# Graph attention layer: softmax weights scaled before the product, denominators on VectorE, part of the split of h on GpSimd

**Trace summary.** One profiled execution on the slowest core, in us unless ns is written; L12 is line 12 of the kernel. 1 busy time (PEld: TensorE's weight loads), 2 busy tenths in 40 slices (PEclk: granted clock), 3 DMA queues, 4 the chain that ended last, 5 costly groups with the idle time before them and its releaser, 6 DMA issues.

```text
span 2275.6 us, 43639 instructions
## 1 busy us (share of the span) xinstructions
PE 2214.4 (97%) x15920; PEld 1119.4 (49%) x15920; DVE 1681.5 (74%) x3119; ACT 1163.9 (51%) x1841; POOL 372.0 (16%) x266
## 2 busy tenths in 40 slices
PE   5999999999999999999999999999999999999999
PEld 2555454544445444454545544454444544545554
DVE  6778767777677776777877778777777777777774
ACT  4555545455554555454554546555455544555453
POOL 0211112111122111121111211112111112111121
PEclk9999999999999999999999999999999999999999
DMA  3211112112122021221112211112111122111211
GB/s 102 75 47 47 66 67 75 61 34 70 62 75 71 25 70 62 75 75 43 52 62 70 75 53 42 66 66 75 62 39 65 61 75 74 47 49 61 71 38 38
DMA packets 57928, 138.98 MB, mean 61 GB/s; under 512 B 7776, under 2 KB 7776, under 8 KB 57696
## 3 DMA queue, kind: packets, MB, share of 16 engines
q1 hardware_dynamic: 57696, 135.82, 17.1%
HBM read 68.69 MB, written 67.11 MB: 60 GB/s over the span
## 4 chain that ended last, share of the span: by engine, by line
PE 91%; DVE 4%; issue 3%; ACT 1%; DMA 0%; SPq 0%; DVEq 0%; ACTq 0%; POOLq 0%; POOL 0%
PE acc L291 18%; PE acc L292 18%; PE acc L293 18%; PE vps L273 10%; PE vps L275 10%; PE vps L274 10%; PE small L303 4%; PE small L249 2%; PE r_ps L310 1%; DVE p L617 1%; PE b_ps L263 1%; DMA xs<-in_adj_dram 0%; DVE stats L524 0%; ACT leak L392 0%; DVE a_ps L606 0%
## 5 line engine op out<-in xcount | busy, mean ns | idle before, releaser
L291 PE MATMUL acc<-p_hi,v_hi 128*128 128x512 f16 x2048 | 776.7, 379 | 3.5 <-DVE p_lo L623 3.2
L292 PE MATMUL acc<-p_lo,v_hi 128*128 128x512 f16 x2048 | 776.8, 379 | 0.0
L293 PE MATMUL acc<-p_hi,v_lo 128*128 128x512 f16 x2048 | 776.6, 379 | 0.0
L731 POOL TENSOR_TENSOR res<-res,xs 128x512 f32<-128x512 f32 x256 | 366.4, 1431 | 1882.2 <-ACT res L411 1882.2
L411 ACT ACTIVATE res<-normed,bias_o,unscale_o 128x512 f32<-128x512 f32 x256 | 208.5, 814 | 494.9 <-DVE normed L650 494.9
L273 PE MATMUL vps<-wmT_hi,h_hi 128*128 128x512 f16 x1024 | 388.8, 380 | 1.8 <-DVE v_lo L636 1.8
L617 DVE SCALAR_TENSOR_TENSOR p<-a_ps,A_col,leak 128x512 f32<-128x512 f32 x512 | 359.9, 746 | 40.5 <-ACT leak L392 40.5
L274 PE MATMUL vps<-wmT_lo,h_hi 128*128 128x512 f16 x1024 | 388.6, 379 | 0.0
L275 PE MATMUL vps<-wmT_hi,h_lo 128*128 128x512 f16 x1024 | 388.6, 379 | 0.0
L623 DVE SCALAR_TENSOR_TENSOR p_lo<-p,p_hi 128x512 f16<-128x512 f32 x512 | 333.1, 694 | 0.5 <-ACT p_hi L400 0.4
L400 ACT ACTIVATE p_hi<-p 128x512 f16<-128x512 f32 x512 | 305.0, 627 | 53.1 <-DVE p L617 52.2
(11 more groups left out here) (70 smaller groups left out, 1566.0 us busy)
## 6 DMA issues: line engine op xcount, KB each, us to landing
xs<-in_x_dram SPq DMA_DIRECT2D x128, 512.0 KB, 3.8
out_dram<-res SPq DMA_DIRECT2D x256, 256.0 KB, 2.2
xs<-in_adj_dram SPq DMA_DIRECT2D x1, 1024.0 KB, 10.4
res<-in_L_gnn_wq_dram SPq DMA_DIRECT2D x1, 256.0 KB, 6.8
res<-in_L_gnn_wk_dram SPq DMA_DIRECT2D x1, 256.0 KB, 7.5
wqk_col<-in_L_gnn_wq_dram SPq DMA_DIRECT2D x1, 2.0 KB, 7.3
wqk_col<-in_L_gnn_wk_dram SPq DMA_DIRECT2D x1, 2.0 KB, 7.4
bias_o<-in_L_gnn_bm_dram SPq DMA_DIRECT2D x1, 2.0 KB, 7.6
```

What stands on the lines that cost most here:

```text
L291: pe.matmul(ps[:, :], v_hi[:, nt, cols], p_hi[:, hf, nt, :], start=(nt == 0), stop=False)
L292: pe.matmul(ps[:, :], v_hi[:, nt, cols], p_lo[:, hf, nt, :], start=False, stop=False)
L293: mm = pe.matmul(ps[:, :], v_lo[:, nt, cols], p_hi[:, hf, nt, :], start=False, stop=(nt == NT - 1))
L731: pool.tensor_tensor(res[:, k, :], res[:, k, :], xs[:, b[1], ot, hf * HALF:(hf + 1) * HALF], ALU.add).then_inc(s_add, 1)
```

**Starting point.**

| what | value |
|---|---|
| time, median of 3 runs | 2275.55 us |
| profiled execution, own time | 2277.32 us |
| span of its profile | 2275.6 us |
| TensorE matmul busy | 2214.4 us (97%) |
| VectorE busy | 1681.5 us (74%) |
| ScalarE busy | 1163.9 us (51%) |
| GpSimd busy | 372.0 us (16%), mean 1431 ns for one add of 128x512 |
| granted TensorE clock | 0.998 |
| DMA | 138.98 MB, mean 61 GB/s |
| chain of waits | TensorE 91%, VectorE 4%, issue 3%, ScalarE 1% |

**Computes.**

```python
# x (32, 512, 1024), wm = adj (512, 512)
h = maximum(layernorm(x, axis=-1), 0)
q = einsum('c,bcn->bn', wq, h); k = einsum('c,bcn->bn', wk, h)
scores = leaky_relu(q[:, None, :] + k[:, :, None], 0.01)
att = softmax(scores, axis=-1)
agg = einsum('bcn,bmn->bcm', h, att)
out = x + relu(einsum('oc,bcm->bom', wm, agg) + bm[None, :, None])
```

**Modification.** The softmax weights are divided by their denominators before they are split, through two rows (`ab_row`) that hold the scaled exponentials. The denominators come from VectorE operations that take rows written to DRAM and read back on all partitions, and the scaled columns go through DRAM in the same way. Layer norm, q and k are made two batches ahead, the softmax rows one batch ahead. `x` has one buffer for its normalisation and is loaded a second time into `res` for the residual; `h32` is made on ScalarE and its lower half is taken on GpSimd; the weights live in a ring of three PSUM banks; ScalarE reads a finished unit straight from PSUM. The core of the diff:

```diff
@@ SyncE @@
+            def write_den_rows(b):
+                sp.wait_ge(s_exp, cnt(b, 2, 1))
+                    sp.dma_start(den_dram.rearrange("r p t -> p r t"), cols[:, b[1], 0:2, :]).then_inc(s_dw, 16)
+            def load_den_rows(b):
+                sp.wait_ge(s_dw, cnt(b, 16, 16))
+                sp.dma_start(den_row[:, :, :].rearrange("p r n -> p (r n)"),
+                             den_dram.rearrange("r p t -> (r p t)").partition_broadcast(P)).then_inc(s_dr, 16)
+            def write_ab_rows(b):
+                sp.wait_ge(s_dn, cnt(b, D_OPS, D_OPS))
+                    sp.dma_start(ab_dram.rearrange("r t p -> p r t"), ab_col[:, :, :]).then_inc(s_aw, 16)
+            def load_ab_rows(b):
+                sp.wait_ge(s_aw, cnt(b, 16, 16))
+                sp.dma_start(ab_row[:, :, :].rearrange("p r n -> p (r n)"),
+                             ab_dram.rearrange("r t p -> (r t p)").partition_broadcast(P)).then_inc(s_ar, 16)
+            def period(b, one, two, three):
+                store(b, 0)
+                for k in range(1, U):
                     store(b, k)
+                    if one:
+                        load_residual(nxt(b), k - 1)
+                        if k == 3:
+                            write_ab_rows(nxt(b))
+                        if k == 4:
+                            load_ab_rows(nxt(b))
+                    if three and k == 6:
+                        for c in range(CT):
+                            load_x(nxt(b, 3), c)
+                if one:
+                    load_residual(nxt(b), U - 1)
+                if two:
+                    write_den_rows(nxt(b, 2))
+                    load_den_rows(nxt(b, 2))
@@ TensorE @@
-            def period(b, more):
-                unit(b, 0, {1: lambda: spread_z(b, 1)})
-                denominator(b, 0)
-                unit(b, 1, {3: lambda: spread_reciprocal(b, 0)})
...
+            def period(b, one, two):
+                for k in range(U):
+                    unit(b, k)
+                if one:
                     for nt in range(NT):
+                        if two and nt == 2:
+                            project_qk(nxt(b, 2))
+                        if two and nt == 5:
+                            spread_qmax(nxt(b, 2))
+                        v_tile(nxt(b), nt)
@@ ScalarE @@
+                act.activation(h_hi[:, b[1], ct, :], xs[:, ct, :], ACT.Relu, bias=shift,
+                               scale=scale).then_inc(s_hhi, 1)
+                wait(act, s_hlo, cnt(b, CT, ct - 1))
+                act.activation(h32[:, ct % 2, :], xs[:, ct, :], ACT.Relu, bias=shift,
+                               scale=scale).then_inc(s_h32, 1)
...
+                wait(act, s_plo, cnt(b, G, t - RING + 1 if t >= RING else 0))
+                act.activation(ring[t % RING][:, :], ab_row[:, 1, hf * HALF:(hf + 1) * HALF], ACT.Copy,
+                               scale=cols[:, b[1], 1, nt:nt + 1]).then_inc(s_lk, 1)
...
+            def v_slots(b, two):
+                leak(b, 0)
+                leak(b, 1)
+                for nt in range(NT):
+                    v_upper(b, nt)
+                    p_upper(b, nt)
+                    if nt < NT - 2:
+                        leak(b, nt + 2)
+                    if two and nt == 5:
+                        exponentials(nxt(b))
+            def period(b, one, two):
+                leak(b, NT)
+                leak(b, NT + 1)
+                for nt in range(NT):
+                    p_upper(b, NT + nt)
+                    if nt < NT - 2:
+                        leak(b, NT + nt + 2)
+                    if nt == 2:
+                        relu(b, 0)
+                    if nt == 4:
+                        relu(b, 1)
+                    if nt == 6:
+                        relu(b, 2)
                 relu(b, 3)
                 relu(b, 4)
+                if two:
+                    normalise(nxt(b, 2), 0)
                 relu(b, 5)
+                if two:
+                    normalise(nxt(b, 2), 1)
+                    normalise(nxt(b, 2), 2)
                 relu(b, 6)
+                if two:
+                    normalise(nxt(b, 2), 3)
+                relu(b, 7)
+                if one:
+                    v_slots(nxt(b), two)
@@ VectorE @@
+            def denominator(b, nt):
+                if nt == 0:
+                    dve.wait_ge(s_exp, cnt(b, 2, 2))
+                    dve.wait_ge(s_dr, cnt(b, 16, 16))
+                for part in range(DEN_PARTS):
...
+                    dve.scalar_tensor_tensor(out=den_out[:, nodes], in0=den_row[:, 0, nodes],
+                                             scalar=cols[:, b[1], 2, nt:nt + 1], in1=den_row[:, 1, nodes],
+                                             op0=ALU.mult, op1=ALU.max,
+                                             accum_out=den_part[:, part, nt:nt + 1]).then_inc(s_dn, 1)
+            def weight(b, t):
...
+                dve.scalar_tensor_tensor(out=ring[t % RING][:, :], in0=ab_row[:, 0, hf * HALF:(hf + 1) * HALF],
+                                         scalar=cols[:, b[1], 0, nt:nt + 1], in1=ring[t % RING][:, :],
+                                         op0=ALU.mult, op1=ALU.max).then_inc(s_p, 1)
+            def v_slots(b, two):
+                weight(b, 0)
+                for nt in range(NT):
+                    if nt < NT - 1:
+                        weight(b, nt + 1)
+                    v_lower(b, nt)
+                    p_lower(b, nt)
+                    if two and nt == 2:
+                        q_head(nxt(b))
+                    if two and nt == 4:
+                        q_tail(nxt(b))
+            def period(b, one, two):
+                weight(b, NT)
+                for nt in range(NT):
+                    if nt < NT - 1:
+                        weight(b, NT + nt + 1)
+                    if one:
+                        denominator(nxt(b), nt)
+                    p_lower(b, NT + nt)
+                if one:
+                    row_scales(nxt(b))
+                if two:
+                    for ct in range(CT):
+                        statistics(nxt(b, 2), ct)
+                    normaliser(nxt(b, 2))
+                if one:
+                    v_slots(nxt(b), two)
@@ GpSimd @@
+                pool.tensor_tensor(res[:, k, :], res[:, k, :], y[:, k % 2, :], ALU.add).then_inc(s_add, 1)
+            def h_lower(b, ct):
+                pool.wait_ge(s_hhi, cnt(b, CT, ct + 1))
+                pool.wait_ge(s_h32, cnt(b, CT, ct + 1))
+                pool.tensor_tensor(h_lo[:, b[1], ct, :], h32[:, ct % 2, :], h_hi[:, b[1], ct, :],
+                                   ALU.subtract).then_inc(s_hlo, 1)
+            def period(b, two):
+                for k in range(5):
                     finish(b, k)
+                if two:
+                    h_lower(nxt(b, 2), 0)
+                finish(b, 5)
+                if two:
+                    h_lower(nxt(b, 2), 1)
+                    h_lower(nxt(b, 2), 2)
+                finish(b, 6)
+                if two:
+                    h_lower(nxt(b, 2), 3)
+                finish(b, 7)
```

More of the change, by code:

```diff
@@ L47, in gnn_layer @@
     HALF = N // 2
-    MT = HALF // P
     U = 2 * OT
     G = 2 * NT
-    assert C == O == 512 and HALF == 512 and B % 2 == 0
+    RING = 3
+    assert C == O == 512 and HALF == 512 and B % 2 == 0 and B >= 8
     PAIRS = B // 2 - 1
@@ L107, in gnn_layer @@
         qmax = sb("qmax", [P, 1])
[L108 to L112, removed]
+        logs = sb("logs", [P, 3, NT])
+        cols = sb("cols", [P, 2, 3, NT])
+        den_part = sb("den_part", [P, 2, NT])
+        den = sb("den", [P, NT])
+        ab_col = sb("ab_col", [P, 2, NT])
+        den_dram = nc.dram_tensor("den_rows", (2, P, NT), F32, kind="Internal").ap()
+        ab_dram = nc.dram_tensor("ab_rows", (2, NT, P), F32, kind="Internal").ap()
         acc = [bank("acc0"), bank("acc1")]
         vps = [bank("vps0"), bank("vps1")]
-        a_ps, b_ps, r_ps = bank("a_ps"), bank("b_ps"), bank("r_ps")
+        ring = [bank(f"p_ring{i}") for i in range(RING)]
         small = bank("small")
@@ L127, in gnn_layer @@
         s_w = sem("wm_loaded")
-        s_wx = sem("x1_may_load")
-        s_x = [[sem(f"x_loaded_{j}_{c}") for c in range(CT)] for j in range(2)]
-        s_id = sem("constants_ready")
+        s_x = [sem(f"x_loaded_{c}") for c in range(CT)]
+        s_xr = [sem(f"x_residual_loaded_{k}") for k in range(U)]
+        s_id = sem("identity_ready")
         s_abs = sem("abs_sums")
@@ L145, in gnn_layer @@
         s_exp = sem("exponentials")
-        s_bc = sem("z_spread")
-        s_cl = sem("log_ab_ready")
-        s_a = sem("a_ready")
+        s_dw = sem("den_rows_written")
+        s_dr = sem("den_rows_loaded")
+        s_dn = sem("denominator_chain")
+        s_aw = sem("ab_rows_written")
+        s_ar = sem("ab_rows_loaded")
         s_lk = sem("leak_ready")
-        s_p = sem("numerator_ready")
+        s_p = sem("weight_ready")
         s_phi = sem("p_hi_ready")
```

(179 more changed lines are left out.)

240 lines of the change are left out of this document (65 added, 175 removed).

**Predicted.** TensorE was taken to bound the loop: 64 + 3 + 2.3 + 1.5 = 70.8 us a period, 31 times 2195 us, plus 79 us start and 42 us last units: 2316 us, taken as 2310 us, range 2170 to 2365 us.

**Outcome.** The edit saved 6.2% of the run time.

The changed kernel takes 2133.72 us (median; 2133.49 to 2134.28) against 2275.97 us in the same comparison: a ratio of 0.9377, 95% interval 0.9361 to 0.9393. It is 142 us, 6.2%, faster. The forecast was 2310 us with a range of 2170 to 2365 us, so both the direction and the range missed.

What follows compares the result with a forecast made beforehand.

Steps and rivals of the forecast that it cites:

- TensorE bounds the loop: Loop: TensorE sets the period; 4.9 us of its 71.2 us and most short waits go, about 64 us stay.
- The start costs about 79 us: Start of the kernel: both DRAM round trips lie exposed before the first unit, about 79 us.
- VectorE gets the denominators' rows 6 to 7 us into the period: Row round trip: 2 us for the write, 7 us for loading 1 MB; rows come 6 to 7 us in.
- Eight steps of four VectorE operations take 2.84 us each: VectorE's weights: last `p_lo` at 28.4 us, unit 4 wants it at 25, about 3 us of wait.
- Statistics 5.5 us and normaliser 4 us behind it: After the last `p_lo`: these and two 1.23 us ScalarE passes delay unit 5's relu; unit 7 waits about 2.3 us.
- The last subtraction on GpSimd ends 1.5 us after the projection wants it: Period's end: GpSimd subtractions take 2.5 to 2.9 us each; the last makes the projection wait some 1.5 us.
- The three waits: Added to each period's 64 us: 3 us at unit 4, 2.3 us at unit 7, 1.5 us at the projection.
- strongest way to the other side: Loop: rows land early, VectorE never waits, late relus vanish; period 67 us, kernel about 2200 us; chance of faster 0.40.

**Why the forecast missed.**

The main cause of the gain is TensorE work that is no longer there: 128 one-column matmuls and 16 small transposes per batch, 157 us in the old trace. With the column sums alone put back as dead work the kernel took 96 us more (2230.0 us), with the transposes alone 44 us more (2177.8 us); the two added up make 140 of the 142 us gained. Put back in one kernel they cost more, 213 us (2347.0 us), mainly because a pause of TensorE comes in that neither alone has at that length (53 us in all). The periods say the same without them: away from the turn of the loop a period went from 68.82 to 63.87 us, 4.95 us, and the work that is gone from it is 4.92 us. GpSimd's share of the change carries little of the gain: with the lower half of h back on VectorE the kernel took 2139.0 us, 5 us more.

The rest of the balance nearly cancels. Unit 0 starts 25.3 us later than before: the first batch's scaled columns and rows travel through DRAM ahead of its weights (10.9 and 4.4 us, up to 76.1 us), and TensorE also waits 18.2 us for the lower half of the second batch's h and 5.3 us for the maximum of its q before that unit. How the 25.3 us divide between the two was not tested. 24.1 us of waits for the reciprocals are gone, and 18.3 us of waits for relus have come, both behind a pause of VectorE at the turn of the loop that the two kernels share. 157 + 24.1 - 18.3 - 25.3 is 138 us.

Point by point:

- *TensorE bounds the loop, and about 64 us of work per batch stay.* Right: two successive projections lie 63.87 us apart, the mean period is 64.6 us. The way there was not quite: the forecast started from a period of 71.2 us, took off 4.9 us of instructions and let most short waits go with them. That period was the longer of two kinds, and its wait at the turn of the loop went only in part (up to 2.2 us before, up to 1.5 us after).
- *The start costs about 79 us.* Right in size: unit 0 starts at 81.7 us.
- *VectorE gets the denominators' rows 6 to 7 us into the period.* Wrong, and the first step of the forecast that failed. 7 us for 1 MB was stretched from a 512 KB load of 3.8 us, as if the whole of that grew with size. Measured were 1.6 us for the small write and 4.5 us for the 1 MB, so the rows came 2.9 us into the period, just before VectorE had finished its last weights. The 7 us were not far off for the other 1 MB load of a period, which is issued among other transfers and took 6.3 us. The Trainium skill, page "DMA: Bandwidth & Descriptors", section "Anatomy of one DMA — SWDGE (gpsimd) path", fits one transfer that GpSimd issues by about 2.0 us fixed and the bytes over 436 GB/s; an estimate by it is 4.4 us for 1 MB. The 4.5 us of the lone load agree, though SyncE's queue issued it; the 6.3 us of the other do not.
- *Eight steps of four VectorE operations take 2.84 us each, so the last lower half of the weights (`p_lo`) comes at 28.4 us, and unit 4 waits 3 us.* Wrong in size. Steps start 2.60 us apart, as an operation starts before the record of the one before has ended (0.69 us long, next start after 0.60 us). With the rows on time the last one came at 22.9 us, and no wait was left. The Trainium skill, page "Perfetto Trace Analysis", section "Optimizing Scalar/DVE Operations", says that an instruction's profiled latency includes a write acknowledgement that overlaps the next instruction; the trace agrees.
- *Statistics 5.5 us and normaliser 4 us behind it, then relu 5 late, 2.3 us of wait for unit 7.* The order was right, the sizes were 4.84 and 3.0 us, and with the earlier start the relu was done 34.8 us into the period, when unit 7 wanted it at about 36.
- *The last subtraction on GpSimd ends 1.5 us after the projection wants it.* It takes 2.13 us and not 2.5 to 2.9 us, and ended 1.7 us before the projection (1099.2 against 1100.87 us).

The three waits, 6.8 us a period, hung on one chain with its head in the first wrong size. They put the period at 70.8 us against 64.6 measured, some 190 us over 31 periods, and so more than account for the error of 176 us. A second step does not hold in the one run that bears on it: the three waits were added up, as if the same lateness were paid three times. With the rows loaded twice, so that they came 7.5 us into the period, TensorE waited once in each of 31 periods, 3.3 us at unit 2 for the relu that the late weights held up, and not at units 4 and 7 or at the projection. That kernel took 2287.6 us, 154 us more and not the 81 to 106 us expected, because after each of these waits the matmuls ran at 1.2 GHz for a while (0.43 us apart against 0.22, granted clock 0.81 to 0.85 over 20 us), which cost some 67 us. So its closeness to the forecast's 2310 us is luck: one wait and a clock loss that the forecast did not have stand in the place of three waits.

The forecast's strongest way to the other side, with rows that land in time, named the right event but still priced the period at 67 us and the kernel at 2200 us.

What stays open: with sums and transposes together TensorE paused 13 times for 4.1 us where the loop turns (2347.0 us). No releaser is shown. The sums alone gave at most 0.6 us there, the transposes alone none. VectorE's pause at the same place, about 2.4 us in the kernels before and after, has no releaser either.

**What to carry to other kernels.**

On a TensorE-bound kernel, count every instruction that leaves the TensorE stream at its start-to-start cost, then test the new waits one by one against the idle time of the engine that must serve them; here VectorE had 12 us a period to spare. When a forecast hangs on one transfer of a size that the trace doesn't have, separate the fixed part from the part that grows, ask what else the queue carries at that moment (4.5 or 6.3 us for the same 1 MB here), and compute a second outcome for the case that it lands in time, since all later waits in the chain vanish with it. Do not add up waits of one chain either: once the engine has been held up, it asks for the next thing later. Take an engine's pace from the starts of successive operations, not from their mean lengths.

**What the runs showed of the hardware.**

- One-column float16 matmuls with a fresh weight tile each start 24.7 ns apart (64 in 1.58 us), so 4096 of them cost 101 us. The Trainium skill, page "TensorE: Matmul & The Clock Gate", section "Wait — 56ns, not 53.3ns?", puts the floor of start-to-start at about 25 ns; the trace agrees.
- With the denominator rows loaded twice, a wait of TensorE in each period (3.3 us on the mean, 4.6 us at the longest) was followed by matmuls at 1.2 GHz. The wait of 1.46 us before 1000.43 us in the changed kernel was not (granted clock 1.00 from 1000 to 1010 us), but one of 0.81 us before 630.37 us in the other kernel was (0.67 from 629 to 634 us), so the length alone does not decide. A wait can thus cost nearly twice its length: 154 us for 85 us of added waits.
- The write of 2048 single floats to DRAM in node order took 11.8 us in the loop (issued at 1078.58 us, its reader issued at 1090.35 us), while 8 KB in runs of eight floats took 1.6 us. It lies in a slack stretch of the loop, but stands in full in the start (10.9 us).
- An `accum_out` on VectorE adds an instruction of 0.08 us to the record, but two such operations still start 0.67 us apart, against 0.65 us from a weight to the operation behind it.
- At the turn of the loop VectorE paused 13 times with no releaser shown: 31.0 us in all in the kernel before, 29.8 us after, and 46.7 us with the 128 column-sum matmuls per batch put back.
